# A width-three convolution by six products for four outputs in place of four products for two, in a layer on eight cores

## The chip, the cores and the metric

The kernel runs on the 8 cores of one Trainium2 chip. Each core does the same program on its own 1024 of the 8192 tokens; nothing is exchanged between cores. A core has TensorE (PE, matmuls), VectorE (DVE), ScalarE (ACT), GpSimd (POOL) and SyncE (SP, which only issues transfers here). The metric is the device time of the slowest core in microseconds.

## What is computed

The layer normalises its input, runs a convolution of width 3 from 4096 to 3072 channels, attention in blocks of 128 tokens on its three thirds, a projection back to 4096 channels, and multiplies by a gate from a router over 64 experts. Cut to what matters:

```python
xn = _layernorm(x, axis=-1)                       # x: 2 x 4096 x 4096
x_ = lax.conv_general_dilated(xn, conv_w, ...) + conv_b    # width 3, 4096 -> 3072
q, k, v = jnp.split(x_, 3, axis=-1)               # blocks of 128 tokens
qh, kh, vh = q @ wq + bq, k @ wk + bk, v @ wv + bv          # 16 heads of 64
p = softmax(causal(qh * scale @ kh^T)); o = p @ vh
s = (o @ wo + bo) @ proj_w + proj_b
g = silu(xn * w_sum + w_dense @ expert_bias)      # router, best 8 of 64
out = x + s * g
```

## The kernel before

The convolution makes two neighbouring outputs from four products. For output pairs the tokens are split into even and odd ones. The input side is done once: for each of 32 chunks of 128 input channels, TensorE transposes the normalised tile into PSUM, ScalarE copies it to SBUF (`esb`, `osb`), and VectorE and POOL make four sums or differences of 512 columns (two bits of 256 tokens) each, in bf16, into `vreg`, which lies over the normalised input. POOL makes one of the four and copies two single columns at the edges.

The filter side is streamed. There are 24 passes, one for each 128 output channels; a pass has 8 units, a unit four chunks of input channels. `prep(n)` loads the three taps of a unit (768 KB, fp32) on SP's queue into one of NF = 3 slots `fsl`, and makes the four filter planes in one of NU = 3 slots `usl`: ScalarE scales the two outer taps (one operation of 128x1024), VectorE adds and subtracts the middle tap (three of 128x512, through `stm`). `conv_unit(n)` then has 16 matmuls of 512 columns, four products for four chunks. Each product has a PSUM bank of its own; two sets of four banks alternate between passes. `prep` runs LOOK = 2 units ahead of `conv_unit` in program order.

At the end of a pass `evac_parts` combines the four banks: five parts (one on ScalarE, four on VectorE) that are handed out one per unit of the next pass (`drip`), so each stands behind the filter work of a unit in its engine's order. The result is one tile of a ring of nine, `cvr`.

The order of the passes is 0 to 8, the q product, 9 to 16, the k product, 17 to 23, the v product. The first pass runs chunk by chunk together with the input side. `proj_unit` makes 1/8 of q or k (16 matmuls of 512); q goes out to a buffer in HBM (`d_qh`) by a store on SP, and comes back before the attention. Weights wv, wo, pw are loaded on POOL's queue, with a cast, into `vreg` as pass 23 frees it. The attention (`at_s` to `at_o`, 16 half blocks) and the output projection `wo_group` follow, then the final stage, 32 pieces with gate and residual.

Every engine runs its own list in order; the lists are written out by this code, and engines wait on semaphores (`Eng.wait`). The operations on VectorE and POOL go through the helper `tt` (line 208 of the kernel before), ScalarE's through `act` (212), matmuls through `mm` (201) and `tr` (205), so rows carry these lines.

Of the kernel before, what the change touches and what calls it, by code (L numbers as in the profile page):

```python
# [12 lines left out]
D = 4096  # L13
# [3 lines left out]
NF = 3  # L17
NU = 3
LOOK = 2
UNITS = 8  # L20

B_V = 0
B_F = 131072
B_U = B_F + NF * 6144
B_CV = B_U + NU * 4096
CVR = 9
B_KH = B_CV + CVR * 2048
B_TA = B_KH + 16384
# [49 lines left out]
def build_program():  # L78
# [24 lines left out]
    d_ones = din("ones2", [2, 128])  # L103
    d_out = nc.dram_tensor("out", [8, 128, D], F32, kind="ExternalOutput").ap()
    d_qh = nc.dram_tensor("qhs", [128, 8192], BF16, kind="Internal").ap()
    d_pbs = nc.dram_tensor("pbs", [2, 32, 128], BF16, kind="Internal").ap()

    with contextlib.ExitStack() as es:
# [40 lines left out]

        xn = f32v(B_V, 8 * D).rearrange("p (j f) -> p j f", j=8)  # L150
# [13 lines left out]
        esb = [f32v(B_KH + 4160 * i, 516) for i in range(2)]  # L164
        osb = [f32v(B_KH + 4160 * i + 2080, 516) for i in range(2)]
# [20 lines left out]
        ebv = bfv(B_U, D, 64)  # L186
        pbhl = AL[64:66, B_U // 2:B_U // 2 + D]
# [22 lines left out]
        def act(out, in_, func, *toks, bias=0.0, scale=1.0, accum=None, tok=True):  # L210
            if accum is None:
# [32 lines left out]
        def ln_var(j, rows, k):  # L244
# [4 lines left out]
                       bias=t_eps[rows, :], scale=4.0)  # L249
# [18 lines left out]
        k_xen = ln_apply(8, xe, r2, ln_coef(8, r2, k), 1)[0]  # L268
        ed = PS[:, 0:64].rearrange("p (c s) -> p c s", c=NCH)
# [69 lines left out]
        def h2(a):  # L339
            return a.rearrange("p (h f) -> p h f", h=2)  # L340
# [546 lines left out]
```

How the kernel before makes its waits and increments, by code:

```python
    def wait(self, *toks):  # L48
        for t in toks:
            if t is None:
                continue
            s, v = t
            if self.got.get(s.h.name, 0) >= v:
                continue
            self.got[s.h.name] = v
            self.ops.append(lambda e, s=s, v=v: e.wait_ge(s.h, v))
# [1 line left out]
    def do(self, f, *toks, tok=False):  # L58
        self.wait(*toks)
        if not tok:
            self.ops.append(f)
            return None
        self.sem.n += 1
        self.ops.append(lambda e: f(e).then_inc(self.sem.h, 1))
        return (self.sem, self.sem.n)
# [1 line left out]
    def dma(self, sem, out, in_, *toks):  # L67
        self.wait(*toks)
        sem.n += 16
        self.ops.append(lambda e: e.dma_start(out=out, in_=in_).then_inc(sem.h, 16))
        return (sem, sem.n)
```

## Time and profile before

| | |
|---|---|
| median of 2 runs | 1243.3 us (1243.01 to 1243.59) |
| profiled execution, slowest core (core 6) | span 1243.0 us; cores 1234.9 to 1243.0 |
| PE busy | 1060.6 us, 85% |
| DVE busy | 723.1 us, 58% |
| ACT busy | 428.4 us, 34% |
| POOL busy | 166.3 us, 13% |
| chain that ended last | PE 76%, DVE 9%, DMA 8% |
| matmuls of 128x512 bf16 | 3946 recorded, mean 381 ns |

The page gives busy time per engine, the span in 40 slices with the clock that TensorE was granted, the transfers, the chain of work that ended last, and the costliest groups of instructions. Matmuls overlap, so the mean of one is longer than the distance between two. An engine's busy share is a mean over stages that differ, so the stages are read apart: loading and normalising (to 73 us), input side with the first pass (to 176), passes 1 to 23 with q and k (185 to 888), v product (to 943), attention (to 1082), final stage.

### The profile page before, as it was taken

The page shows a single profiled execution, that of the slowest core. Times are in us where ns is not written, and L with a number is a line of the kernel's source. Part 1 is how long each engine was busy: PE and PEld are TensorE (multiplying, and loading weights), DVE is VectorE, ACT ScalarE, POOL GpSimd, SP SyncE. Part 2 cuts the span into 40 slices and gives each one's busy share as a digit, 9 for nine tenths or more (in the row PEclk, how much of TensorE's full clock was granted, in tenths as well). Part 3 has the DMA queues.
Part 4 walks back from the last instruction along what each step waited for, and adds up shares of the span by engine and source line. Part 5 has one row for each costly group of instructions (what it writes and reads, how often), then busy time and mean ns, then how long its engine had stood idle before and what let it go on. Part 6 is the DMA issues. An engine that isn't in the chain of part 4 may idle for free.

```text
span 1243.0 us, 15637 instructions; the slowest of 8 cores (1234.9 to 1243.0 us)
## 1 busy us (share of the span) xinstructions
PE 1060.6 (85%) x5167; PEld 486.1 (39%) x5196; DVE 723.1 (58%) x1098; ACT 428.4 (34%) x688; POOL 166.3 (13%) x160
## 2 busy tenths in 40 slices
PE   1069989998999979999999999999953565799997
PEld 1034434443444434444444444444421343433332
DVE  7889977775665336666663566666313444354544
ACT  4764333332332323333332433333104454322221
POOL 0057740000000000000000000001200000045444
PEclk9999999998999989999999999999985666699999
DMA  9931128775666387777775667777998000167775
GB/s 288 345 104 51 52 78 255 227 230 175 229 229 204 134 250 248 229 229 228 228 229 165 227 228 229 228 229 218 196 188 144 1 1 1 69 177 226 211 223 180
DMA packets 48008, 229.44 MB, mean 185 GB/s; under 512 B 6356, under 2 KB 6644, under 8 KB 44532
## 3 DMA queue, kind: packets, MB, share of 16 engines
q1 hardware_dynamic: 42872, 213.99, 55.0%
q0 software_dynamic: 3856, 13.27, 6.4%
q10 hardware_dynamic: 1200, 1.16, 0.3%
q8 instruction: 43, 0.70, 0.2%
q14 instruction: 37, 0.30, 0.1%
HBM read 222.79 MB, written 18.89 MB: 194 GB/s over the span
## 4 chain that ended last, share of the span: by engine, by line
PE 76%; DVE 9%; DMA 8%; issue 3%; SPq 2%; ACT 2%; POOLq 0%; DVEq 0%; ACTq 0%
PE PS L201 74%; DVE AL L208 7%; DMA AL<-qhs 4%; DMA AL<-x 3%; PE PS L205 2%; SPq L70 2%; ACT AL L212 1%; DMA AL<-cw 1%; DVE tNm L653 1%; DVE AL L239 0%; ACT AL L214 0%; DVEq L56 0%; POOLq L818 0%; DVE tRr L672 0%; DVE tWmT L473 0%
## 5 line engine op out<-in xcount | busy, mean ns | idle before, releaser
L201 PE MATMUL PS<-AL 128*128 128x512 bf16 (+3 forms) x4586 | 965.9, 380 | 26.7 <-DVE AL L208 17.5
L201 PEld LDWEIGHTS PS<-AL 128*128 128x128 bf16 (+3 forms) x4608 | 427.0, 102 | 550.2 <-issue 99.3
L208 DVE TENSOR_TENSOR AL<-AL 128x512 bf16<-128x512 f32 (+1 forms) x672 | 457.0, 726 | 245.0 <-PE PS L201 205.5
L212 ACT ACTIVATE AL<-AL 128x1024 bf16<-128x1024 f32 x193 | 203.4, 1054 | 429.3 <-PE PS L201 384.2
L208 POOL TENSOR_TENSOR AL<-AL 128x512 bf16<-128x512 f32 (+1 forms) x64 | 117.6, 1838 | 328.9 <-DVE AL L208 275.6
L205 PE MATMUL PS<-tI128f,AL 128*128 128x128 f32 (+2 forms) x300 | 42.6, 283 | 72.5 <-ACT AL L212 66.6
L70 POOL DMA_DIRECT2D AL<-wv x8 | 4.3, 568 | 693.2 <-PE PS L201 693.2
L809 DVE SCALAR_TENSOR_TENSOR AL<-AL,tSc,PS 128x1024 f32<-128x1024 f32 x32 | 40.9, 1280 | 77.2 <-PE PS L201 77.2
L212 ACT ACTIVATE AL<-PS 128x512 f32<-128x512 f32 (+2 forms) x88 | 56.6, 679 | 82.1 <-DVE AL L208 32.3
L208 DVE TENSOR_TENSOR AL<-PS,AL 128x512 f32<-128x512 f32 (+1 forms) x80 | 71.9, 899 | 20.1 <-ACT AL L212 17.9
L212 ACT ACTIVATE AL<-AL,tScb 128x1024 f32<-128x1024 f32 x32 | 36.7, 1147 | 113.1 <-DVE AL L809 113.1
L205 PEld LDWEIGHTS PS<-tI128f,AL 128*128 128x128 f32 (+2 forms) x300 | 36.0, 154 | 84.4 <-issue 79.3
L214 ACT ACTIVATE AL<-PS,tNm 128x128 f32<-128x128 f32 x128 | 44.9, 378 | 58.7 <-DVE tNm L653 58.7
L205 PE MATMUL PS<-tI,AL 128*128 128x128 bf16 x128 | 15.0, 290 | 50.1 <-DVE AL L208 50.1
L239 DVE BATCH_NORM_STATS2 AL<-AL 128x6 f32<-128x512 f32 (+1 forms) x72 | 44.7, 677 | 10.2 <-DMA AL<-x 6.7
L212 ACT ACTIVATE AL<-AL,tNmh,tRh 128x1024 f32<-128x1024 f32 (+1 forms) x33 | 40.9, 1307 | 13.3 <-DVE tNmh L253 13.3
L653 DVE TENSOR_REDUCE tNm<-PS 128x4 f32<-128x512 f32 x32 | 20.6, 686 | 36.1 <-PE PS L201 36.1
L201 PE MATMUL PS<-tMask,tI 128*128 128x512 bf16 x25 | 12.5, 574 | 25.3 <-DMA AL<-qhs 23.9
L208 DVE TENSOR_TENSOR AL<-AL,PS 128x512 f32<-128x512 f32 (+1 forms) x48 | 32.7, 682 | 0.5
L205 PEld LDWEIGHTS PS<-tI,AL 128*128 128x128 bf16 x128 | 11.5, 129 | 53.6 <-issue 53.6
L315 DVE CAST AL<-AL 128x1024 bf16<-128x1024 f32 x16 | 10.9, 692 | 30.4 <-PE PS L201 30.4
L214 ACT ACTIVATION_READ_ACCUMULATOR AL<-PS,tNm 128x1 f32 x128 | 27.9, 218 | 0.0
(51 smaller groups left out, 219.2 us busy)
## 6 DMA issues: line engine op xcount, KB each, us to landing
AL<-cw SPq DMA_DIRECT2D x192, 768.0 KB, 5.2
AL<-x SPq DMA_DIRECT2D x16, 1024.0 KB, 32.7
AL<-x SPq DMA_DIRECT2D x32, 512.0 KB, 4.7
out<-AL SPq DMA_DIRECT2D x32, 512.0 KB, 5.3
AL<-pw POOLq DMA_DIRECT2D x8, 1024.0 KB, 52.3
AL<-wq SPq DMA_DIRECT2D x8, 512.0 KB, 3.8
AL<-wk SPq DMA_DIRECT2D x8, 512.0 KB, 4.0
qhs<-AL SPq DMA_DIRECT2D x1, 2048.0 KB, 9.4
```

The source lines that it names most:

```text
L70: self.ops.append(lambda e: e.dma_start(out=out, in_=in_).then_inc(sem.h, 16))
L201: return PE.do(lambda e: e.matmul(out, lhsT, rhs, start=start, stop=stop, skip_group_check=skip), *toks, tok=tok)
L205: return PE.do(lambda e: e.transpose(out, in_, ident), *toks, tok=tok)
L208: return eng.do(lambda e: e.tensor_tensor(out, a, b, op), *toks, tok=tok)
L212: return AC.do(lambda e: e.activation(out, in_, func, bias=bias, scale=scale), *toks, tok=tok)
L214: return AC.do(lambda e: e.activation(out, in_, func, bias=bias, scale=scale, accum_out=accum), *toks, tok=tok)
L239: k = DV.do(lambda e, c=c: e.bn_stats(stats[rows, s0 + 6 * c:s0 + 6 * c + 6], src[rows, 512 * c:512 * c + 512]), loads[c * len(loads) // 8 ...
L315: k1 = DV.do(lambda e: e.tensor_copy(uq[u], fq[f]), k, u_free[u], tok=True)
L653: a[n]["max"] = DV.do(lambda e, par=par, o=o: e.reduce_max(t_nm[:, o:o + 4], bS[i][par].rearrange("p (q t) -> p q t", q=4), axis=AX.X, neg ...
L809: z_tok[m] = DV.do(lambda e, i=i, t=t, sb0=sb0: e.scalar_tensor_tensor(gw[i], xg[i], t_sc[:, t:t + 1], bank(sb0 + 2, 2), ALU.mult, ALU.add ...
```

## The change

Four neighbouring outputs are now made from six products. The tokens are split four ways, so a product has 256 columns, and a unit has 24 matmuls of 256 columns. The interpolation points are 0, infinity and two symmetric pairs (`PTA`, `PTB`).

- Input side: per chunk ScalarE has five operations (two copies of 512 columns, two scaled ones of 256 into the single buffer `tT`, one for edge columns), VectorE eight `scalar_tensor_tensor` of 256 columns, through a PSUM bank `bM` and an SBUF tile `m13`, and POOL two additions of 512.
- Filter side: per unit ScalarE has two operations of 128x1024 and one of 128x512 (the middle tap scaled in place, `zb`), POOL one addition of 128x1024 (`ke`), VectorE two operations of 128x1024 (`ev` plus and minus the middle tap). There are four load slots (NF), three slots `esl` for the half sums.
- Evacuation: six parts, ten operations of 256 columns on VectorE and three on ScalarE. Two sets of three banks alternate.
- q stays in SBUF (`qh`, no store); banks of `proj_unit` rotate among three; the weights of v come over SP's queue and are converted by ScalarE and VectorE; pw comes in four quarters; the mask is loaded late on POOL's queue.

```diff
+            f, u, e = n % NF, n % NU, n % NE
             if kind == "conv":
                 k = SY.dma(S(f"sF{f}"), fsl[f].rearrange("p t f -> p (t f)"), d_cw[p, g], *f_free[f])
                 us = usl[u].rearrange("p v c f -> p v (c f)")
-                k1 = act(us[:, 0::3, :], fsl[f][:, 0::2, :], AF.Copy, k, u_free[u], scale=2.0)
-                st = stm[n % 2]
-                k2 = tt(DV, st, fsl[f][:, 0, :], fsl[f][:, 2, :], ALU.add, k)
-                tt(DV, us[:, 1, :], st, fsl[f][:, 1, :], ALU.add, k2, u_free[u], tok=False)
-                k3 = tt(DV, us[:, 2, :], st, fsl[f][:, 1, :], ALU.subtract)
+                g20, g02 = fsl[f][:, 0:2, :], fsl[f][:, 1::-1, :]
+                ev, zb = esl[e], fsl[f][:, 2, :]
+                zz = zb.unsqueeze(1).to_broadcast([128, 2, 512])
+                kh_ = act(ev, g20, AF.Copy, k, e_free[e], scale=0.5)
+                kz = act(zb, zb, AF.Copy, scale=PTA)
+                ke = tt(GP, ev, ev, g02, ALU.add, kh_, k)
+                kc = act(us[:, 4:6, :], g20, AF.Copy, *u_free[u], scale=3.0)
+                tt(DV, us[:, 0:2, :], ev, zz, ALU.add, ke, kz, *u_free[u], tok=False)
+                ku = tt(DV, us[:, 2:4, :], ev, zz, ALU.subtract)
+                f_free[f] = [ke, kc, ku]
+                e_free[e] = ku
+                u_ready[n] = [kc, ku]
...
+                for v in range(6):
+                    k = mm(PS[:, 512 * setb + 256 * v:512 * setb + 256 * v + 256], usl[u][:, v, cc, :],
+                           vreg[:, v, c, :], c == 0 and v % 2 == 0, c == NCH - 1,
+                           tok=(cc == 3 and v == 5), skip=True)
...
+                k_ta = act(tT[:, 0, :], bE[:, 256:512], AF.Copy, k_v[c - 1][1] if c else None, scale=-2.5)
+                k_c5 = act(X13, bO.rearrange("p (a f) -> p a f", a=2), AF.Copy, k_to)
+                k_t0 = act(tT[:, 1, :], bO[:, 0:256], AF.Copy, scale=-2.5)
...
+                k_g1 = tt(GP, tT, tT, X03, ALU.add, k_t0)
+                k_v0 = tt(GP, vreg[:, 4:6, c, :], tT, Xsh, ALU.add, k_g1, k_ed2)
...
+            def d2():
+                st["w"] = stt(P[3], tb[:, 256:512], 4.0, P[0], ALU.mult, ALU.subtract, st["d2"])
+                st["v1"] = tt(DV, tb[:, 256:512], tb[:, 256:512], P[0], ALU.subtract, st["w"])
+                st["y1"] = act(of4(cvr[i], 1), b8(tb[:, 256:512]), AF.Identity, st["v1"], *cv_free[i],
+                               bias=t_cbT[:, p:p + 1], scale=2.0 * PTA)
...
-                if kind == "q":
-                    k_qsp = SY.dma(S("sQS"), d_qh, kh.rearrange("p c t -> p (c t)"), ke)
...
-        for kc in range(8):
-            k_wv = GP.dma(S("sWV"), wvb[kc], d_wv[128 * kc:128 * kc + 128, :], k_unit23[0])
...
+            if s == 0:
+                k_mk = GP.dma(S("sC3"), t_mask4, d_mask4, *f_free[0], *f_free[1], *f_free[2], *f_free[3])
```

How the order on the engines changes is read from the two programs. First VectorE in a pass of the middle, before: filter operations are 128x512, and what carries PS is a part of the evacuation.

```order
L208 TENSOR_TENSOR AL<-AL 128x512 x15
L208 TENSOR_TENSOR AL<-PS,AL 128x512
L208 TENSOR_TENSOR AL<-AL 128x512 x3
L208 TENSOR_TENSOR AL<-PS,AL 128x8x64
L208 TENSOR_TENSOR AL<-AL 128x512 x3
L208 TENSOR_TENSOR AL<-AL,PS 128x512
L208 TENSOR_TENSOR AL<-AL 128x512 x3
L208 TENSOR_TENSOR AL<-AL,PS 128x8x64
```

The same place in the changed program (line 216 is its `tt`, 527 the evacuation's helper):

```order
L216 TENSOR_TENSOR AL<-AL 128x1024 x8
L216 TENSOR_TENSOR PS<-PS,AL 128x256
L527 SCALAR_TENSOR_TENSOR AL<-PS,tCbh,AL 128x256
L216 TENSOR_TENSOR AL<-AL 128x1024 x2
L216 TENSOR_TENSOR PS<-PS,AL 128x256
L216 TENSOR_TENSOR AL<-PS,AL 128x256
L216 TENSOR_TENSOR AL<-AL 128x1024 x2
L527 SCALAR_TENSOR_TENSOR PS<-AL,PS 128x256
L216 TENSOR_TENSOR AL<-AL,PS 128x256
```

The three filter operations of a unit have become two of double width, with both inputs in AL, which is SBUF; one evacuation operation per unit has become two of half width, each with an input in PS.

Second POOL, before, from the end of the first pass on:

```order
L375 COPY AL<-tEdge 128x1
L377 COPY AL<-tEdge 128x1
L208 TENSOR_TENSOR AL<-AL 128x2x256
L70 DMA AL<-wv 128x1024 x8
L70 DMA AL<-wo 128x1024 x8
L70 DMA AL<-pw 128x4096 x8
```

and in the changed program:

```order
L216 TENSOR_TENSOR AL<-AL 128x512
L216 TENSOR_TENSOR AL<-AL 128x2x256
L216 TENSOR_TENSOR AL<-AL 128x1024 x183
L75 DMA AL<-wo 128x1024 x8
L75 DMA AL<-pw 128x1024 x8
L75 DMA AL<-mask 128x512
L642 MEMSET AL 64x4096
```

POOL had no operation in passes 1 to 23 and now has 183 of 128x1024 there, all ahead of its transfers; the mask stands behind wo and the first quarter of pw.

Third ScalarE in a pass, before and then changed:

```order
L212 ACTIVATE AL<-AL 128x2x512 x8
L212 ACTIVATE AL<-PS,tCbT 128x512
```

```order
L220 ACTIVATE AL<-AL 128x1024
L220 ACTIVATE AL<-PS 128x512
L220 ACTIVATE AL<-PS,tCbT 128x256
L220 ACTIVATE AL<-AL 128x1024
L220 ACTIVATE AL<-AL 128x512
L220 ACTIVATE AL<-AL 128x1024 x2
L220 ACTIVATE AL<-AL 128x512
L220 ACTIVATE AL<-AL 128x1024 x2
L220 ACTIVATE AL<-AL 128x512
L220 ACTIVATE AL<-AL 128x1024
L220 ACTIVATE AL<-AL,tCbT 128x8x32
```

One operation per unit has become three, and the row with 128x8x32 (y1) is a part of the evacuation that reads what VectorE wrote three rows of its own order before.

## Rows read from the trace of the kernel before

**Rows 1.** Busy time by stage: length, then us and instructions per engine, clock, DMA.

```profile
core 6: us, PE busy (x) PEld busy (x) DVE busy (x) ACT busy (x) POOL busy (x), PEclk, DMA share, GB/s
...
73.00:176.00 103.00, 95.21 (x504) 46.13 (x504) 100.56 (x122) 41.96 (x72) 75.83 (x94) 1.00 0.17 54
...
185.00:888.00 703.00, 688.93 (x3173) 311.89 (x3178) 419.97 (x694) 225.79 (x237) 12.73 (x24) 0.99 0.71 220
888.00:943.00 55.00, 28.45 (x129) 12.60 (x130) 8.20 (x12) 5.46 (x9) 0.54 (x1) 0.81 1.03 185
943.00:1082.00 139.00, 81.63 (x667) 53.27 (x674) 60.88 (x96) 68.66 (x288) 0.00 (x0) 0.63 0.15 34
1082.00:1243.00 161.00, 152.77 (x626) 54.04 (x638) 77.38 (x64) 38.00 (x33) 74.93 (x32) 0.99 0.66 196
```

**Rows 2.** Timeline of a middle pass, ScalarE and VectorE: start us, us, instruction [idle before].

```profile
508.70 1.06 ACT L212 ACTIVATE AL<-AL 128x1024 bf16<-128x1024 f32 x1 [2.40 <-PE PS L201]
512.15 1.06 ACT L212 ACTIVATE AL<-AL 128x1024 bf16<-128x1024 f32 x1 [2.40 <-PE PS L201]
515.60 1.06 ACT L212 ACTIVATE AL<-AL 128x1024 bf16<-128x1024 f32 x1 [2.40 <-PE PS L201]
...
501.80 1.90 DVE L208 TENSOR_TENSOR AL<-AL 128x512 bf16<-128x512 f32 x3 [1.56 <-PE PS L201]
```

**Rows 3.** Timeline, TensorE after two holes, and SP's store ahead of the first.

```profile
438.00 0.33 SPq L70 DMA_DIRECT2D qhs<-AL  x1
...
451.76 0.59 PE L201 MATMUL PS<-AL 128*128 128x512 bf16 x1 [8.28 <-DVE AL L208]
...
942.64 0.58 PE L201 MATMUL PS<-tMask,tI 128*128 128x512 bf16 x1 [23.94 <-DMA AL<-qhs]
```

**Rows 4.** First pass: line 208 by engine (min/median/max ns), its busy time, one collision.

```profile
L208 DVE TENSOR_TENSOR AL<-AL x120: 675/680/1530, 73.4 to 174.7; 128x512 bf16<-128x512 f32 x112, 128x512 f32<-128x512 f32 x8
...
L208 POOL TENSOR_TENSOR AL<-AL x32: 1259/1312/1490, 73.5 to 170.3; 128x512 bf16<-128x512 f32 x32
...
73.40:175.40 102.00, 99.96 (x121) 42.70 (x32) 1.00 0.17 53
...
104.33 1.26 POOL L208 TENSOR_TENSOR AL<-AL 128x512 bf16<-128x512 f32 x1 [0.20 <-POOL AL L377]
...
104.61 1.53 DVE L208 TENSOR_TENSOR AL<-AL 128x512 bf16<-128x512 f32 x1
```

**Rows 5.** Matmuls of 256 columns in the output projection: group, then timeline.

```profile
L201 PE MATMUL PS<-AL 128*128 128x256 bf16 x256 | 37.9, 322 | 3.9 <-DVE AL L208 3.9
...
1010.06 3.15 PE L201 MATMUL PS<-AL 128*128 128x256 bf16 x14 [0.95 <-DVE AL L208]
...
1016.45 1.72 PE L201 MATMUL PS<-AL 128*128 128x256 bf16 x14
```

**Rows 6.** Groups by form: count, busy us, mean ns, idle before: prices of the nearest operations.

```profile
L212 ACT ACTIVATE AL<-AL 128x1024 bf16<-128x1024 f32 x192 | 202.8, 1057 | 429.3 <-PE PS L201 384.2 <-DMA AL<-cw 45.1
...
L212 ACT ACTIVATE AL<-PS 128x512 f32<-128x512 f32 x64 | 35.0, 596 | 55.5 <-DVE AL L208 32.3 <-PE PS L205 17.2 <-PE PS L201 4.1
...
L212 ACT ACTIVATE AL<-PS,tBoT 128x256 bf16<-128x256 f32 x16 | 7.6, 473 | 32.1 <-PE PS L201 32.1
...
L208 DVE TENSOR_TENSOR AL<-AL,tRr 128x1024 bf16<-128x1024 f32 x16 | 19.6, 1225 | 1.7
...
L733 DVE TENSOR_SCALAR AL<-PS,tBoT 128x256 bf16<-128x256 f32 x16 | 7.7, 484 | 33.2 <-PE PS L201 33.2
```

**Rows 7.** Final stage by line, min/median/max ns: POOL's addition, VectorE's operation beside it.

```profile
L208 POOL TENSOR_TENSOR AL<-AL x32: 2337/2342/2346, 1089.6 to 1237.7; 128x1024 f32<-128x1024 f32 x32
...
L809 DVE SCALAR_TENSOR_TENSOR AL<-AL,tSc,PS x32: 1279/1280/1281, 1082.2 to 1232.1; 128x1024 f32<-128x1024 f32 x32
```

**Rows 8.** Timeline: a wait of VectorE for itself, a hand-over from VectorE to ScalarE.

```profile
875.94 0.69 DVE L208 TENSOR_TENSOR AL<-AL 128x512 bf16<-128x512 f32 x1 [0.17 <-DVE AL L208]
...
1140.23 1.28 DVE L809 SCALAR_TENSOR_TENSOR AL<-AL,tSc,PS 128x1024 f32<-128x1024 f32 x1 [2.07 <-PE PS L201]
...
1141.60 1.15 ACT L212 ACTIVATE AL<-AL,tScb 128x1024 f32<-128x1024 f32 x1 [3.33 <-DVE AL L809]
```

**Rows 9.** Transfers by source: issuing queue, count, size of each, median us to landing.

```profile
AL<-wq SPq DMA_DIRECT2D x8, 512.0 KB, 3.8
...
AL<-wv POOLq DMA_DIRECT2D x8, 256.0 KB, 14.4
AL<-wo POOLq DMA_DIRECT2D x8, 256.0 KB, 23.1
```

More of the change, by code:

```diff
@@ L15 @@
 EPS = 1e-5
-NF = 3
+ROOT = 0.5 ** 0.5
+PTA = ROOT
+PTB = 2.0 * ROOT
+NF = 4
 NU = 3
+NE = 3
 LOOK = 2
@@ L380, in build_program @@
[L380 to L389 removed]
+                X0, X2 = xc[i][:, 0:256], xc[i][:, 257:513]
@@ new lines, in build_program, with two @@
+                X1, X3 = xc[i][:, 513:769], xc[i][:, 770:1026]
+                def two(first, step):
+                    return xc[i][:, first:first + 2 * step].rearrange("p (a f) -> p a f", a=2)[:, :, 0:256]
+                X02, X13 = two(0, 257), xc[i][:, 512:1026].rearrange("p (a f) -> p a f", a=2)[:, :, 1:257]
+                X03 = bass.AP(X0.tensor, X0.offset, [X0.ap[0], [770, 2], [1, 256]])
+                Xsh = bass.AP(X0.tensor, X0.offset + 1, [X0.ap[0], [768, 2], [1, 256]])
+                Xed = bass.AP(X0.tensor, X0.offset + 256, [X0.ap[0], [513, 2], [1, 1]])
@@ new lines, in proj_unit @@
+            dst, bias, sc = (qh, t_bqT, 0.125) if kind == "q" else (kh, t_bkT, 1.0)
+            for h in range(2):
+                b = pj["at"] % 3
+                pj["at"] += 1
+                PE.wait(*pj["free"][b])
+                for kc in range(8):
+                    k = mm(bank(setb + b), uq[u][:, 128 * kc:128 * kc + 128],
+                           cvr[(cv0 + kc) % CVR][:, 512 * h:512 * h + 512],
+                           kc == 0, kc == 7, *cv_tok[cv0 + kc], tok=(kc == 7))
+                ke = act(dst[:, g, 512 * h:512 * h + 512], bank(setb + b), AF.Identity, k, k_bq,
+                         bias=bias[:, g:g + 1], scale=sc)
+                pj["free"][b] = [ke]
@@ L534, in proj_unit @@
+            u_free[u] = [k]
+            if g == UNITS - 1:
+                for kc in range(8):
+                    cv_free[(cv0 + kc) % CVR] = [k]
             return ke
@@ L788, in build_program @@
             load(m)
-        PE.wait(last["exp"], a[NHB - 2]["exp"], last["pts"], last["o"], *k_ao[3], k_eb, k_pb)
+        PE.wait(last["exp"], a[NHB - 2]["exp"], last["pts"], last["o"], *k_ao[3], k_eb)
         DV.wait(last["s"], rd["sc"])
@@ L870, in _prep @@
         m = dict(common)
[L871 to L872 removed]
+        m["x"] = cont(np.concatenate([xs[r::4] for r in range(4)], 0).reshape(8, 128, D))
+        m["xe"] = cont(np.concatenate([right, left], 0))
         maps.append(m)
@@ L883 @@
         y = np.asarray(r["out"]).reshape(1024, D)
-        out[c, 0::2] = y[:512]
-        out[c, 1::2] = y[512:]
+        for q in range(4):
+            out[c, q::4] = y[256 * q:256 * q + 256]
     return out.reshape(2, 4096, D)
```

372 lines of the change are left out of this document (182 added, 190 removed).

## The prediction

> **What bounds the kernel now.** I read the table by stage first, because the share of busy time over the whole span mixes six stages. In the stage of passes 1 to 23 with the q and k products (185 to 888 us) TensorE is busy 688.93 of 703 us, VectorE 419.97, ScalarE 225.79, and POOL only with the issue of transfers [rows 1]. So TensorE is the bound there, and the other engines follow it. The timeline gives the beat: ScalarE's conversion for a unit comes at 508.70, 512.15 and 515.60 us, 3.45 us apart, and is released by a matmul each time; VectorE's three operations for a unit take 1.90 us [rows 2]. A pass of 8 units is 8 x 3.45 = 27.6 us. Only two large holes are left: 8.28 us at 451.76, where the weights of pass 9 come late behind the store of the queries on SP, and 23.94 us at 942.64, where the scores wait for the queries to be read back [rows 3].
>
> The stage of the first pass (73 to 176 us) looks different: there VectorE is the one that never rests, 100.56 of 103 us [rows 1], and here the reader should look at single operations. VectorE's 120 tensor-tensor operations have a median of 680 ns but a maximum of 1530, and sum to 99.96 us [rows 4]. Operations overlap by some 0.08 us (three take 1.90 us, so one costs 0.605 [rows 2]), so 120 would need 72.6 us. The other 27.4 us, over POOL's 32 operations in the same stretch, are 0.86 us for each. The pair in the timeline shows it: POOL's operation runs from 104.33 for 1.26 us, VectorE's next starts at 104.61 and takes 1.53 us in place of 0.68 [rows 4]. A VectorE operation with two inputs in SBUF stands still while POOL's operation streams: 0.85 us for 128x512.
>
> **The change, step by step.** *TensorE.* A unit becomes 24 matmuls of 256 columns with weights of their own in place of 16 of 512. The output projection has such matmuls: one lasts 322 ns in the mean, and late in a group 14 take 1.72 us, so they follow each other every 0.108 us; at the start of the same group, at the half clock, 14 take 3.15 us, 0.218 each [rows 5]. A unit is 2.6 us, a pass 20.8: TensorE alone would give back 6.8 us a pass, 156 us over 23 passes.
>
> *ScalarE.* Per unit two 128x1024 (1057 ns) and one 128x512 (596 ns) [rows 6]: 2.7 us. Just above TensorE, below what follows.
>
> *VectorE.* Per unit two tensor-tensor operations of 128x1024, both inputs in SBUF, one repeated by a stride of zero; the attention's normalisation is exactly that form, 1225 ns [rows 6]. Less the overlap of 0.08, the two cost 2.28 us. Ten evacuation operations of 128x256 per pass replace four of 128x512; the nearest row has 484 ns [rows 6], 0.40 with the overlap, so 0.8 us for each of the five parts that VectorE runs. These read one input in PSUM.
>
> *POOL.* Per unit one tensor-tensor of 128x1024 fp32. In the final stage this form takes 2342 ns, all 32 within 9 ns, and VectorE's operations with one PSUM input beside it show 1279 to 1281 ns [rows 7]: those do not meet POOL. Alone POOL could hold a unit of 2.5 us.
>
> *The two together.* VectorE's pair has both inputs in SBUF, so the pair and POOL's operation exclude each other, as in the first pass. What does a 128x1024 operation of POOL hold? From below, twice 0.85 = 1.70 us; from above 0.85 plus all by which it is longer, 2.34 - 1.26 = 1.08, so 1.93 us. I take 1.93, since POOL's part outside the hold should not grow with the tile. A unit then needs 2.28 + 1.93 = 4.21 us (3.98 at the lower bound) and TensorE waits: 33.7 us a pass, where 27.6 stood.
>
> The Trainium skill (SBUF — State Buffer, section "SBUF: two separate sides") says that the pair of ports which VectorE and GpSimd share is an exclusive lock, held for the whole instruction, also against a VectorE operation with two SBUF inputs. By that the unit would be 2.28 + 2.34 = 4.62 us. The trace agrees on the exclusion and not on its length: 0.85 of 1.26 us [rows 4].
>
> Two things come on top. The evacuation's third part makes ScalarE write one output (y1) from a value that VectorE makes only after the pair of that unit; ScalarE's next first copy stands behind it in order, and POOL behind that. So once a pass nobody uses the ports for VectorE's two operations (0.8 and a self-wait of 0.17 [rows 8]), y1 (0.4), the copy (1.06), POOL's start before it holds (0.28, 104.33 to 104.61) and three hand-overs of 0.1 (1141.51 to 1141.60 [rows 8]): 2.9 us. The other four parts, 3.2 us, hide behind POOL's hold or do not; I take half, 1.6. **A pass: 33.7 + 2.9 + 1.6 = 38.2 us** (31.8 + 2.9 = 34.7 to 39.8). 23 passes: +10.6 each, **+244 us** (+163 to +281). During q and k, which stay 27.6 us each, the planes of two units are made ahead, two units less after each: **-17** (-8 to -17).
>
> *First pass.* Per chunk of 128 input channels POOL now has two operations of 128x512 through one buffer tT, which ScalarE refills only when the second is done. The ring: hand-over 0.1, ScalarE 256 columns (0.37), 512 (0.49), 256 (0.47) from 473 and 596 ns less overlap [rows 6], hand-over 0.1, POOL 1.26, its self-wait 0.20 [rows 4], POOL 1.26: 4.25 us. Each fourth chunk adds POOL's operation for a unit, some 1.2 us beyond ScalarE's copies, and 1.6 for VectorE's pair in POOL's way. (4 x 4.25 + 2.8) / 4 = 4.95 us a chunk, 158 for 32, where 102 stood [rows 4]; with 3 for the longer copies ahead of the first chunk, **+59** (+34 if the ring alone counts, +75 if the whole pair and POOL's whole operation add). VectorE's eight operations, 8 x 0.40 = 3.2 us a chunk, lie inside the ring.
>
> *Queries and tail.* The queries stay in SBUF: the hole of 8.28 goes, **-8**. From the last matmul of pass 23 (about 888.4) to the scores were 54.2 us: evacuation 4, v product 27.6, the hole. After: v's weights come over SP in eight transfers like wq's (3.8 us each, four slots [rows 9]) and four of them wait for the conversion of the others, so v starts some 8 us after the pass, and the scores at 37: **-17** (0 to -24). The mask is now a transfer on POOL's queue behind wo and a quarter of pw. Eight transfers of wv and eight of wo landed there in the median 14.4 and 23.1 us after issue [rows 9], so I put the mask, behind 16 such ones that start as the pass ends, 25 to 35 us after it, hidden by the v product; without that cover the whole 17 is gone. Attention (139 us at a mean clock of 0.63) and the final stage (161) keep their work [rows 1].
>
> The sum, against the profiled span of 1243.0, which the median of 1243.3 matches: 1243 + 244 - 17 + 59 - 8 - 17 = **1504 us**. Bounds: 1243 + 163 - 17 + 34 - 8 - 24 = 1391 and 1243 + 281 - 8 + 75 - 8 = 1583.
>
> **Rivals.** *A, faster.* POOL's long operation does not hold VectorE up: its accesses fall into the gaps. Then ScalarE and VectorE (2.28 + 10 x 0.40 / 8 = 2.8) set the unit: 22.4 a pass, 24 with part of the ScalarE chain, 23 x -3.6 = -83; with +34, -8 and -17: 1169 us. For it: only 128x512 operations of POOL were seen beside VectorE. Against it: each of the 32 cost 0.86 on average. It decides if POOL's hold is below some 0.5 us; at 0.5 the unit is 2.8, a pass 26.9 with its extras, and the gain of 16, the two holes and the lead after q and k pay for the first pass: no change.
>
> *B, the clock falls.* TensorE will work 2.6 of 4.8 us, 55%; in the attention stage it is busy 81.63 of 139 us and the mean clock is 0.63 [rows 1]. At 1.2 GHz a unit is 24 x 0.218 = 5.2 us, a pass 41.6, 23 x 14 = 322: 1582 us. Against it: at that clock TensorE is busy all the time, as in the 64 matmuls of the output projection, whose later rows are at full speed [rows 5].
>
> *C, the hold is the whole instruction* (this is the page's rule above): POOL's 2.34 us counts in full, 4.62 a unit, 41.5 a pass, +320: 1580 us. Against it the 0.85 of 1.26.
>
> **Numbers.** The sum as worked out: 0.67. B 0.11, C 0.08, A 0.10, and 0.04 for a hold near 0.5 us, which ends within 2%, about what a measurement of this kernel can tell from no change. Slower 0.67 + 0.11 + 0.08 = 0.86, same 0.04, faster 0.10. The likeliest alone has 1391 to 1583; leaving out A, the even case and little at both ends gives 1390 to 1595.
>
> **What would show it.** In the changed profile the busy share of TensorE in the passes should fall to some 55%, its waits should name VectorE, VectorE's 128x1024 operations should be of two kinds, near 1.2 us and near 3.1, and POOL's a mix of 2.34 and more; one pass should last 38 us and the first stage 160. If VectorE's pair stays at 1.2 us each, A holds. If the clock row falls in the passes, B. If the long kind is near 3.6 us, C. Scores that wait for the mask break the tail's term.

## The result and the profile after

The changed kernel takes 1607.7 us (1605.7 to 1609.7) where the kernel before takes 1243.3: a ratio of 1.292, with an interval of 1.290 to 1.295. It is slower, as forecast, but by 364 us and not by 261, and the time lies above the upper end of the range, 1595. The profiled execution has a span of 1603.8 us. From here on line 209 is a matmul, 213 a transpose, 216 a tensor-tensor operation and 220 a ScalarE activation.

The page of the changed kernel, busy times and three of its groups (busy us, mean ns, then the idle time before them and what ended most of it):

```profile
span 1603.8 us, 20471 instructions; the slowest of 8 cores (1599.1 to 1603.8 us)
...
PE 999.9 (62%) x6703; PEld 671.1 (42%) x6732; DVE 1169.8 (73%) x1217; ACT 754.2 (47%) x1221; POOL 727.7 (45%) x341
...
L209 PE MATMUL PS<-AL 128*128 128x256 bf16 (+3 forms) x6122 | 913.4, 321 | 392.4 <-DVE AL L216 335.9
L216 POOL TENSOR_TENSOR AL<-AL 128x1024 f32<-128x1024 f32 (+2 forms) x288 | 698.3, 2431 | 800.4 <-ACT AL L220 578.6
L216 DVE TENSOR_TENSOR AL<-AL 128x1024 bf16<-128x1024 f32 (+1 forms) x401 | 798.4, 2041 | 172.2 <-POOL AL L216 129.4
```

TensorE, which hardly rested in the passes (688.93 of 703 us busy [rows 1]), now stands 335.9 us in waits for this line of VectorE, which makes the filter planes. To see why VectorE is late, take six passes in the middle, from the evacuation of pass 1 to that of pass 7. They are 243.60 us, so 40.6 us a pass. Here are the stage, VectorE's and GpSimd's instructions of line 216 (minimum, median, maximum in ns; these two rows are from 300 to 590 us), VectorE's first groups in the six passes with their busy us and mean ns, and its one kind of wait:

```profile
312.20:555.80 243.60, 156.20 (x1164) 122.82 (x1165) 216.92 (x158) 128.58 (x163) 135.56 (x48) 0.83 0.49 156
...
L216 DVE TENSOR_TENSOR AL<-AL x115: 1205/1212/3381, 299.3 to 586.3; 128x1024 bf16<-128x1024 f32 x115
L216 POOL TENSOR_TENSOR AL<-AL x56: 2345/2870/3417, 298.3 to 580.0; 128x1024 f32<-128x1024 f32 x56
...
L216 DVE TENSOR_TENSOR AL<-AL 128x1024 bf16<-128x1024 f32 x98 | 202.0, 2113 | 26.1 <-POOL AL L216 26.1
L216 DVE TENSOR_TENSOR PS<-PS,AL 128x256 f32<-128x256 f32 x12 | 5.0, 418 | 0.0
...
DVE AL L216 <- POOL AL L216: 26.1, 6, 4.3
```

VectorE is at work 216.92 of 243.6 us and waits 26.1 us in six waits, one per pass: it has become the bound. (The window cuts a few instructions at its edges; 96 belong to six passes.) Its plane instructions are of two kinds. Over the whole trace 229 of 400 of this form last about 1.21 us (16 of them belong to the attention), and 155 last over 2.5 us with a median of 3.36. The pair of lines below shows the second kind. VectorE's two instructions from 702.48 on take 6.66 us together, each of them beside a sum of GpSimd:

```profile
702.48 6.66 DVE L216 TENSOR_TENSOR AL<-AL 128x1024 bf16<-128x1024 f32 x2
...
702.02 2.75 POOL L216 TENSOR_TENSOR AL<-AL 128x1024 f32<-128x1024 f32 x1 [3.55 <-ACT AL L220]
705.64 2.42 POOL L216 TENSOR_TENSOR AL<-AL 128x1024 f32<-128x1024 f32 x1 [0.87 <-ACT AL L220]
```

So a sum holds VectorE up by 3.36 - 1.21 = 2.15 us, of the 2.34 it lasts when nothing disturbs it [rows 7].

Where the 100 us beyond the forecast lie, from the spans of both traces, cut at the last matmul of pass 0, the last of pass 23, the first scores and the first product of the final stage:

| stretch | before, us | after, us | change | forecast | off by |
|---|---|---|---|---|---|
| start and first pass | 183.5 | 264.4 | +81 | +59 | +22 |
| passes 1 to 23, q, k | 706.5 | 993.8 | +287 | +219 | +68 |
| pass 23 to scores | 52.6 | 69.2 | +17 | -17 | +34 |
| attention | 138.9 | 137.1 | -2 | 0 | -2 |
| final stage | 161.5 | 139.3 | -22 | 0 | -22 |

### The profile page after: what moved, and what is told of

The parts are those of the page before. It is cut to its first block, busy times and chain, and to the rows that moved or that the text cites. A ratio compares the mean times of both kernels' runs of the same rounds, so it can differ in the third digit from the quotient of the medians.

```text
span 1603.8 us, 20471 instructions; the slowest of 8 cores (1599.1 to 1603.8 us)
## 1 busy us (share of the span) xinstructions
PE 999.9 (62%) x6703; PEld 671.1 (42%) x6732; DVE 1169.8 (73%) x1217; ACT 754.2 (47%) x1221; POOL 727.7 (45%) x341
## 4 chain that ended last, share of the span: by engine, by line
DVE 35%; PE 30%; issue 13%; POOL 8%; ACT 6%; DMA 5%; DVEq 1%; ACTq 0%; POOLq 0%; SPq 0%
DVE AL L216 28%; PE PS L209 28%; POOL AL L216 8%; ACT AL L220 6%; PE PS L213 2%; DVE AL L247 2%; DMA AL<-wv 2%; DMA AL<-rw 2%; DVE AL L527 1%; DMA AL<-cw 1%; DVE AL L701 1%; DVE PS L216 1%; DVEq L61 1%; DVE PS L527 0%; DVE PS L411 0%
## 5 line engine op out<-in xcount | busy, mean ns | idle before, releaser
L209 PE MATMUL PS<-AL 128*128 128x256 bf16 (+3 forms) x6122 | 913.4, 321 | 392.4 <-DVE AL L216 335.9
L216 POOL TENSOR_TENSOR AL<-AL 128x1024 f32<-128x1024 f32 (+2 forms) x288 | 698.3, 2431 | 800.4 <-ACT AL L220 578.6
L216 DVE TENSOR_TENSOR AL<-AL 128x1024 bf16<-128x1024 f32 (+1 forms) x401 | 798.4, 2041 | 172.2 <-POOL AL L216 129.4
L209 PEld LDWEIGHTS PS<-AL 128*128 128x128 bf16 (+3 forms) x6144 | 614.2, 108 | 690.9 <-issue 494.7
L220 ACT ACTIVATE AL<-AL 128x1024 bf16<-128x1024 f32 (+4 forms) x615 | 497.7, 869 | 339.5 <-PE PS L209 163.7
L220 ACT ACTIVATE AL<-PS 128x512 f32<-128x512 f32 (+4 forms) x177 | 90.0, 557 | 144.4 <-PE PS L213 90.3
L220 ACT ACTIVATE AL<-AL,tScb 128x1024 f32<-128x1024 f32 x32 | 36.8, 1151 | 90.1 <-DVE AL L851 90.1
L411 DVE SCALAR_TENSOR_TENSOR AL<-PS,AL 128x256 bf16<-128x256 f32 (+1 forms) x192 | 69.4, 416 | 3.4
L222 ACT ACTIVATE AL<-PS,AL 128x128 f32<-128x128 f32 x128 | 44.9, 378 | 33.3 <-DVE AL L701 33.3
L216 DVE TENSOR_TENSOR AL<-PS,AL 128x1024 f32<-128x1024 f32 (+1 forms) x56 | 48.7, 870 | 1.1 <-PE PS L209 1.1
L213 PE MATMUL PS<-tI,AL 128*128 128x128 bf16 x128 | 14.4, 281 | 51.1 <-DVE AL L216 51.1
L411 DVE SCALAR_TENSOR_TENSOR PS<-PS,AL 128x256 f32<-128x256 f32 x64 | 24.3, 425 | 20.3 <-ACT AL L220 20.3
```

Source lines behind the costliest of these rows:

```text
L209: return PE.do(lambda e: e.matmul(out, lhsT, rhs, start=start, stop=stop, skip_group_check=skip), *toks, tok=tok)
L213: return PE.do(lambda e: e.transpose(out, in_, ident), *toks, tok=tok)
L216: return eng.do(lambda e: e.tensor_tensor(out, a, b, op), *toks, tok=tok)
L220: return AC.do(lambda e: e.activation(out, in_, func, bias=bias, scale=scale), *toks, tok=tok)
L222: return AC.do(lambda e: e.activation(out, in_, func, bias=bias, scale=scale, accum_out=accum), *toks, tok=tok)
L411: return DV.do(lambda e: e.scalar_tensor_tensor(out, a, s, b, ALU.mult, ALU.add), *toks, tok=tok)
```

## The experiments

Each kernel ran beside the kernel before on the same chip; the times below are its ratio to that kernel, and that ratio times 1243.3 us.

### What VectorE and GpSimd exclude each other by

The first two runs take the exclusion away in two ways. One writes ScalarE's scaled middle tap to a PSUM bank, so that VectorE reads one operand from there (the scaling also moves behind ScalarE's third operation, and a load slot comes free without waiting for VectorE):

```
-                kz = act(zb, zb, AF.Copy, scale=PTA)
...
+                zi = 6 if n < UNITS + LOOK else 6 + n % 2
+                kz = act(bank(zi), zb, AF.Copy, *z_free(zi), scale=PTA)
+                zz = bank(zi).unsqueeze(1).to_broadcast([128, 2, 512])
```

> The changed kernel with the scaled middle tap written to a PSUM bank, so that neither of VectorE's two 128x1024 instructions of a unit reads both operands from SBUF. If VectorE and GpSimd exclude each other only where VectorE takes two operands from SBUF: no 128x1024 of VectorE above 1.5 us, a pass of 26 to 30 us in place of 40.5 (VectorE 8 x 2.4 + 4.9, ScalarE 8 x 2.8 + 1.6), 1340 us (1290 to 1390). Rival, the long instructions come from something else (the clock, ScalarE's order, GpSimd's traffic on any operand): they stay near 3.4 us and the time near 1600.

The other gives the sum to VectorE:

```
-                ke = tt(GP, ev, ev, g02, ALU.add, kh_, k)
+                ke = tt(DV, ev, ev, g02, ALU.add, kh_, k)
```

> The changed kernel with GpSimd's 128x1024 sum of a unit given to VectorE, nothing else. If GpSimd's hold of 2.15 us is the cost: VectorE has three instructions of 1.21 us a unit and none above 1.5, a pass of 8 x 3.63 + 4.9 and part of the y1 bubble = 34 to 37 us, 1490 us (1450 to 1540). Rival, VectorE's own count of work bounds the pass and GpSimd only helps: 8 x (3.36 + 2 x 1.21) + 4.9 = 51 us a pass, over 1800.

Ratios 1.0855 (1.082 to 1.089), 1350 us, and 1.1706 (1.167 to 1.174), 1455 us. VectorE's and GpSimd's instructions in a middle stretch, minimum, median, maximum in ns, first with the tap in PSUM, then with the sum on VectorE:

```profile
L216 DVE TENSOR_TENSOR AL<-AL,PS x152: 420/1214/1222, 299.2 to 589.6; 128x1024 bf16<-128x1024 f32 x143, 128x256 f32<-128x256 f32 x9
L216 POOL TENSOR_TENSOR AL<-AL x72: 2343/2361/2376, 298.5 to 589.4; 128x1024 f32<-128x1024 f32 x72
```

```profile
L216 DVE TENSOR_TENSOR AL<-AL x180: 1212/1219/1227, 300.3 to 589.6; 128x1024 bf16<-128x1024 f32 x120, 128x1024 f32<-128x1024 f32 x60
```

With one operand in PSUM the longest plane instruction is 1222 ns, though GpSimd's sums run beside it as before, and those too are back from a median of 2870 to 2361. A pass falls from 40.5 to about 30 us. Handing VectorE half as much work again also makes the kernel faster: three instructions of 1.22 us beat two of which one waits 2.15; a pass is about 35 us. The bound was thus neither VectorE's work nor GpSimd's speed, but the two standing in each other's way. The Trainium skill (SBUF — State Buffer, section "Who interferes with whom") says that a VectorE instruction with at most one SBUF input, outside its two-port performance modes, does not contend with GpSimd, and one with two SBUF inputs does with a GpSimd instruction that reads SBUF. The longest plane instruction of 1222 ns here, and of 3381 ns in the changed kernel, agree.

The third run puts the exclusion into the kernel before, where no instruction of VectorE depends on the added sum:

```
+                if UNITS + LOOK <= n < 9 * UNITS:
+                    k_pp[0] = tt(GP, pp, pp, pp, ALU.add, k1, k_pp[0])
```

> The kernel before with one GpSimd sum of 128x1024 in FP32 added to each of 62 units of passes 1 to 8, which reads and writes a buffer of its own and feeds nobody. If the exclusion is between engines and needs no shared data: VectorE's three instructions of a unit gain up to the 2.15 us that such a sum holds, less the slack that VectorE has in a pass (27.6 - 8 x 1.9 - 5 = 7 us of it): 8 x 2.15 - 7 = 10 us a pass at the most over 7.75 passes, 1243 + 40 to 80 = 1283 to 1323. Rival, VectorE waits in the changed kernel for GpSimd's result and not for its port: 1243.

Ratio 1.030 (1.024 to 1.037), 1281 us: +37, just under the low end. In 200 us of passes 1 to 8 (line 210 is the tensor-tensor operation there):

```profile
L210 DVE TENSOR_TENSOR AL<-AL x144: 675/691/2406, 199.5 to 398.9; 128x512 bf16<-128x512 f32 x96, 128x512 f32<-128x512 f32 x48
L210 POOL TENSOR_TENSOR AL<-AL x48: 1891/1920/2448, 200.3 to 399.6; 128x1024 f32<-128x1024 f32 x48
...
200.00:400.00 200.00, 175.22 (x776) 76.50 (x775) 179.36 (x211) 55.13 (x56) 95.78 (x48) 0.96 0.58 190
```

A sum whose result nobody reads lengthens VectorE's instructions from 0.68 to up to 2.41 us and fills VectorE from 131.68 us (the kernel before, same window) to 179.36. That settles that the lengthening is not a wait for GpSimd's data. The 144 instructions in the first row are together some 63 us longer than at 0.68 us each, which is 1.3 for each of the 48 sums. That is less than 2.15 for two reasons. This sum reads one buffer twice and lasts 1.89 us where nothing disturbs it, so that a VectorE instruction that stands ready when it comes loses 1.70 us (2.38 in place of 0.68); and many instructions come later in a sum, while six of the sums lengthen none.

The fourth run asks what a hold depends on:

```
+                tt(GP, ev[:, 0, :], ev[:, 0, :], g02[:, 0, :], ALU.add, kh_, k, tok=False)
+                ke = tt(GP, ev[:, 1, :], ev[:, 1, :], g02[:, 1, :], ALU.add)
```

> The changed kernel with GpSimd's 128x1024 sum as two sums of 128x512. If a sum holds VectorE by 0.85 us per 128x512 as in the first pass of the kernel before: 2 x 0.85 = 1.70 in place of 2.15, 3.6 us off a pass, 1525 us (1500 to 1550). Rival, the hold is nearly the whole instruction at this size and depends on the columns: 2 x 1.1 and a start of 0.2 us more, 1600 to 1650.

Ratio 1.2711 (1.268 to 1.274), 1580 us: between the two, and on neither's numbers.

```profile
L216 DVE TENSOR_TENSOR AL<-AL x113: 1208/2282/2296, 298.7 to 571.8; 128x1024 bf16<-128x1024 f32 x113
L216 POOL TENSOR_TENSOR AL<-AL x110: 1259/2246/2255, 299.8 to 566.7; 128x512 f32<-128x512 f32 x110
```

A half holds 2.28 - 1.21 = 1.07 us, and twice that is 2.14: the hold goes with the columns, and 0.19 us of the instruction stays outside it at either size (1.26 - 1.07, 2.34 - 2.15). The rival was right about the hold. What it missed is that more of VectorE's instructions come late in a hold when holds are short. In six passes 84 of 96 halves lengthen an instruction, as 42 of 48 whole sums do, but 24 of the 84 by only 0.35 to 0.86 us. The lengthening is 12.7 us a pass where it is 14.4 in the changed kernel, and a pass is 39.2 us where it is 40.6.

### What the rest of a pass is made of

The ScalarE instruction y1 stands ahead of the next copies in ScalarE's order and waits for VectorE. It was moved one unit later (from the evacuation's third part to its fourth):

```
             def d3():
+                st["y1"] = act(of4(cvr[i], 1), b8(tb[:, 256:512]), AF.Identity, st["v1"], *cv_free[i],
+                               bias=t_cbT[:, p:p + 1], scale=2.0 * PTA)
```

> The changed kernel with ScalarE's y1 instruction put one unit later in its order, behind the next unit's three copies. If ScalarE's 6.2 us wait for y1 in each pass holds up the next half copies and with them GpSimd and VectorE: 2.9 us (the bubble of the prediction) to 6.2 us off each of 23 passes, 1607 - 67 to - 140 = 1465 to 1540. Rival, the held-up work is behind VectorE's queue anyway (the exclusion sets the pass, and copies wait in their three buffers): within 10 us of 1607.

Ratio 1.2517 (1.249 to 1.254), 1556 us: -51, short of the 67 expected. VectorE's waits over the same six passes:

```profile
DVE AL L216 <- POOL AL L216: 13.3, 7, 2.5
```

26.1 us became 13.3, 4.35 a pass became 2.2, and the pass went from 40.6 to 38.5: the bubble is real, and moving y1 takes half of it.

The next run halves TensorE's work: it leaves out the products of every second input chunk in passes 1 to 23, and makes all planes as before:

```
+                if n >= UNITS and cc % 2:
+                    continue
```

> The changed kernel with every second input chunk left out of the convolution products of passes 1 to 23 (TensorE has half the work in each of them, all filter planes are still made). If the exclusion on VectorE and GpSimd sets the pass of 40.5 us: 8 x (2.42 + 2.15) + 1.6 + a y1 bubble of 2.3 explain it without TensorE, passes stay at 39.5 to 40.5, 1585 to 1607 us. Rival, TensorE's half clock (0.82 of full in the passes) holds back ScalarE's third copy and through it the sum: passes of 38 us and less, 1550 or lower.

Ratio 1.2885 (1.285 to 1.293), 1602 us. Its stage, in the order of the columns above:

```profile
312.20:555.80 243.60, 108.64 (x575) 70.49 (x573) 216.93 (x157) 128.83 (x162) 133.86 (x49) 0.65 0.46 155
```

TensorE's granted clock falls to 0.65 of full, from 0.83, with half the products, and VectorE's busy time is the same to 0.01 us; passes stay at 40.7. The mean clock does lie between its two levels (1.2 and 2.4 GHz) in the changed kernel, as rival B had it, but it costs nothing there: with half the products, at a still lower clock, a pass is as long.

### Start, first pass, tail and final stage

The start, with a semaphore of its own for the 16 KB of projection bias:

```
-        AC.dma(S("sC1"), t_pb, d_pb)
...
+        k_pb = AC.dma(S("sPBL"), t_pb, d_pb)
...
-        k = act(t_pbh, t_pb, AF.Copy, k_c1)
+        k = act(t_pbh, t_pb, AF.Copy, k_pb)
```

> The changed kernel with a semaphore of its own for the 16 KB load of the projection bias, so that its copy on ScalarE, ahead of all normalisation, no longer waits for the 1 MB of router weights. If that moved wait is what starts the first pass late: its first transposes come 12 to 18 us sooner (73 to 78 us and not 85 to 91), 1593 us. Rival, the loads of x set the start anyway: no change, 1607.

Ratio 1.282 (1.269 to 1.295): the interval is too wide for a verdict of its own, the traces decide. ScalarE's copy of the bias, in the changed kernel, then here:

```profile
35.28 0.31 ACT L220 ACTIVATE AL<-AL 32x128 bf16<-32x128 f32 x1 [19.80 <-DMA AL<-rw]
```

```profile
15.32 0.29 ACT L220 ACTIVATE AL<-AL 32x128 bf16<-32x128 f32 x1
```

The copy comes 20 us sooner, and the evacuation of pass 0 reaches its second step at 248.8 us in place of 265.9: 17 us.

The first pass, with VectorE's two plane instructions of a unit put two chunks later:

```
-                    prep(c // 4 + LOOK)
+                    planes = []
+                    prep(c // 4 + LOOK, planes)
+                if c % 4 == 2:
+                    planes.pop()()
```

> The changed kernel with VectorE's two filter-plane instructions put two chunks later in the first pass, so that they do not stand and wait there for GpSimd's sum with the transforms of the next chunk behind them. If that wait is what makes a chunk 5.45 us: some 3 us off each of 8 units, 1607 - 20 to - 25 = 1585. Rival, the transforms and GpSimd's own two sums of a chunk set the pace: 1600 to 1607.

Ratio 1.2744 (1.268 to 1.281), 1584 us. The plane instructions in the first pass (91 to 239 us), before this edit and with it:

```profile
L216 DVE TENSOR_TENSOR AL<-AL 128x1024 bf16<-128x1024 f32 x16 | 32.3, 2061 | 27.0 <-POOL AL L216 27.0
```

```profile
L216 DVE TENSOR_TENSOR AL<-AL 128x1024 bf16<-128x1024 f32 x18 | 27.9, 1592 | 8.5 <-POOL AL L216 8.5
```

Of the 27.0 us, 8.5 lie ahead of the first chunk and stay with the edit. The other 18.5 are six waits of 2.9 to 3.3 us, one at the pair of a unit, with the transforms of the next chunk queued behind it; they are gone, and the pairs are shorter too. Pass 0 now ends 26.7 us sooner (the same step of its evacuation at 239.2).

The tail, with the v weights converted after the evacuation of pass 23. The edit does two things more: it drops two loads and conversions that the changed kernel issues twice (it has ten, for eight tiles of weights), and it sends the loads of wo and the projection behind the conversions:

```
+        for x in range(UNITS):
+            prep(len(stream) - UNITS + x)
...
+        GP.wait(*k_wvb)
```

> The changed kernel with the conversions of the v weights put behind the whole evacuation of pass 23 on ScalarE and VectorE, each issued once, and the loads of wo and of the projection behind them. If the evacuation stood behind conversions that waited for their loads: scores start 35 to 50 us after the last matmul of pass 23 and not 69, 1575 to 1590 us. Rival, the v weights come late whatever the order, and their conversions now only follow: within 5 us of 1607.

Ratio 1.2796 (1.274 to 1.285), 1591 us. ScalarE at the end of pass 23 in the changed kernel:

```profile
1269.04 1.06 ACT L220 ACTIVATE AL<-AL 128x1024 bf16<-128x1024 f32 x1 [20.14 <-DMA AL<-wv]
1278.72 1.06 ACT L220 ACTIVATE AL<-AL 128x1024 bf16<-128x1024 f32 x1 [8.63 <-DMA AL<-wv]
1288.76 1.06 ACT L220 ACTIVATE AL<-AL 128x1024 bf16<-128x1024 f32 x1 [8.98 <-DMA AL<-wv]
1292.40 1.06 ACT L220 ACTIVATE AL<-AL 128x1024 bf16<-128x1024 f32 x1 [2.58 <-DMA AL<-wv]
1293.36 0.58 ACT L220 ACTIVATE AL<-PS 128x512 f32<-128x512 f32 x1
```

The last row is the first step of the evacuation of pass 23, whose matmuls ended at 1258.2: it stands behind four conversions that wait for their loads one after the other. With the edit, the scores start 47.5 us after the last matmul (1264.6 to 1312.1) and not 69.2. A load of v weights takes 3.8 us in the median there and 9.6 in the changed kernel. How much each of the three things gives was not separated.

The final stage was tried on the kernel before, with a bias product 64 rows deep in rows 64 to 127, first in its group, where it was 2 rows deep and last:

```
+                mm(bank(sb0 + h), t_ones[64:128, :], ebv[64:128, c0:c0 + 512], True, False)
...
-                s_tok[m] = mm(bank(sb0 + h), t_ones[64:66, :], pbhl[:, c0:c0 + 512], False, True,
-                              tok=(h == 1))
```

> The kernel before with one thing of the changed one: the bias product of the last stage is 64 rows deep (62 of them zero), in rows 64 to 127, and stands first in its group beside the expert product in rows 0 to 63, where it was 2 rows deep and last. A piece of the last stage is 4.83 us there and 4.1 in the changed kernel. If this product explains it, because products in the two halves of the rows run side by side: 2 x 0.32 us off each of 32 pieces, 1243 - 20 = 1223 (1219 to 1228). Rival, the shorter pieces come of the order of tokens or of the projection weights in four parts: 1243.

Ratio 0.980 (0.977 to 0.983), 1218 us: 25 us faster than the kernel before by this edit alone. TensorE there:

```profile
1091.93 0.39 PE L200 MATMUL PS<-AL,tWmT 64*128 64x512 bf16 x1
1091.93 0.39 PE L200 MATMUL PS<-AL,tOnes 64*128 64x512 bf16 x1
1092.15 0.38 PE L200 MATMUL PS<-AL,tWmT 64*128 64x512 bf16 x1
1092.16 0.38 PE L200 MATMUL PS<-AL,tOnes 64*128 64x512 bf16 x1
1092.46 3.63 PE L200 MATMUL PS<-AL 128*128 128x512 bf16 x16
```

The bias product starts with the expert product, within 10 ns, and a piece is 4.1 us. The Trainium skill (TensorE: Matmul & The Clock Gate, section "Part 3: Packing small matmuls — row/col tiling") says that products that take up different tiles of the array can run concurrently in it; these rows agree. The depth and the place of the bias product were changed together, and the run does not show whether the place alone would do.

### All edits together

> The four single edits together: scaled middle tap in PSUM, the bias load with its own semaphore, the v weights' conversions behind pass 23's evacuation, y1 one unit later. If they are independent: 1352 - 15 - 15 - 23 x 2.9 to 5.3 = 1200 to 1255, beside 1243 of the kernel before. Rival, with the exclusion gone the y1 wait is hidden by TensorE's work: 1320.

Ratio 0.9748 (0.972 to 0.978), 1212 us: the changed kernel is faster than the kernel before, once the middle tap is in PSUM and the three orders are mended. A pass is 25.0 us, against 27.6 before. But it also has the cheaper bias product of the final stage, with which alone the kernel before takes 1218 us (ratio 0.977 to 0.983); against that, the six products gain nothing that is clear of the noise yet. The same with the planes of the first pass later:

> The four edits together, and the filter-plane instructions of the first pass two chunks later. If the stall is there without the exclusion too (2.97 us of VectorE, 5.1 of TensorE at one unit): 1214 - 15 to - 25 = 1190 to 1199. Rival: 1214.

Ratio 0.960 (0.958 to 0.962), 1193 us, 25 less than the kernel before with the cheaper bias product. The middle passes of the first of these two, in the order of the columns above:

```profile
312.20:555.80 243.60, 215.50 (x1761) 169.74 (x1764) 200.83 (x271) 191.98 (x250) 162.14 (x70) 0.99 0.76 240
```

All five engines are busy side by side now, and TensorE's clock is back at 0.99.

## Why the prediction was off, step by step

**The mechanism was right.** VectorE's pair and GpSimd's sum exclude each other, TensorE waits for VectorE, and rival A (1169 us) is out: nothing falls into gaps. The two kinds of VectorE instruction came at 1.21 and 3.36 us where 1.2 and 3.1 were named.

**A pass: 38.2 forecast, 40.6 measured, +2.4 x 23 = +55 us.** The pairs alone were right: 18.2 forecast, 8 x 2 x 1.21 - 16 overlaps of 0.08 = 18.1 measured. Two terms were mis-sized.
- *Holds and y1 bubble.* These belong together. Forecast were 8 holds of 1.93, 15.4 us, and 1.9 of the bubble beside VectorE's own two operations in it (its terms add up to 3.0 and not 2.9). A hold is 2.15, but only seven of eight sums meet VectorE (42 of the 48 in six passes): 14.4. The eighth runs in the bubble, where VectorE waits 4.34 us for it once in every pass. Together that is 18.7, **+1.4**. The rows of one such wait:

```profile
331.81 0.42 DVE L216 TENSOR_TENSOR AL<-AL,PS 128x256 f32<-128x256 f32 x1
332.32 0.51 ACT L220 ACTIVATE AL<-AL,tCbT 128x256 bf16<-128x256 f32 x1 [7.95 <-DVE AL L216]
332.74 3.97 ACT L220 ACTIVATE AL<-AL 128x1024 f32<-128x1024 f32 x5
333.98 4.76 POOL L216 TENSOR_TENSOR AL<-AL 128x1024 f32<-128x1024 f32 x2 [7.77 <-ACT AL L220]
336.57 3.25 DVE L216 TENSOR_TENSOR AL<-AL 128x1024 bf16<-128x1024 f32 x1 [4.34 <-POOL AL L216]
```

VectorE ends its operation, y1 and then the half copy follow on ScalarE, GpSimd's first sum runs from 333.98 for 2.35 us, and only then can VectorE go on. The forecast counted 0.28 us of this sum, up to where its hold begins, as if VectorE could start its pair there; but the pair needs the sum's result. Moving y1 gave 2.1 us back.

- *Evacuation, 1.6 and 0.97 in the bubble, as half of 3.2 was taken to hide behind holds:* ten instructions a pass of about 0.42 with overlap are 3.5, and a wait of VectorE for itself 0.1. Five of the 42 holds were some 0.7 shorter, so well under 1 us a pass was hidden. **+1.0.** GpSimd mostly runs beside the pair, not beside the evacuation.

**How the hold was misread.** Of the collision at 104.33 [rows 4], 0.85 us were taken as the hold and 0.41 of GpSimd's 1.26 as outside it, and 2.34 - 0.41 gave 1.93. But the 1.26 was not GpSimd's own time. An earlier instruction of VectorE was still running when the addition started, until 104.69, and in all 32 collisions of that pass the addition ends 0.90 us after the end of such an instruction: VectorE held GpSimd up as well. A second one, with the earlier instruction and the one held up in one row:

```profile
124.42 1.46 POOL L208 TENSOR_TENSOR AL<-AL 128x512 bf16<-128x512 f32 x1
124.29 2.14 DVE L208 TENSOR_TENSOR AL<-AL 128x512 bf16<-128x512 f32 x2 [0.17 <-PE PS L201]
```

GpSimd takes 1.46 us here, and VectorE's second instruction loses 0.85 us again. Where a sum met nothing, its time and the loss of a VectorE instruction that stood ready differ by 0.19 us in all three forms: 2.34 and 2.15, 1.26 and 1.07 (halves), 1.89 and 1.70 (the sum that feeds nobody). With 0.19 for 0.41 the forecast of the hold would have been 2.15. How long the addition of the first pass takes undisturbed, the trace of the kernel before does not show. Rival C, the whole instruction, was a little nearer (2.34 against 2.15). Its 1580 us and rival B's 1582 were the nearest of all forecasts by luck: B's mechanism had no part in the time, and C had the other terms as they stood.

**The lead after q and k, -17, did not come.** The two passes around q with q last 36.9 + 68.7 = 105.6 us, around k 36.8 + 75.5 = 112.3; two passes and a product of 27.6 would be 108.6. That is -3 and +4, +18 against the forecast. With the +2.4 per pass it makes the +68 of the table, to within 5 us. The trace shows why, though no run tests it. At the end of the q product, which is at 622.2:

```profile
616.00 1.57 ACT L220 ACTIVATE AL<-AL 128x1024 f32<-128x1024 f32 x2
617.25 2.35 POOL L216 TENSOR_TENSOR AL<-AL 128x1024 f32<-128x1024 f32 x1 [34.88 <-ACT AL L220]
619.84 4.52 DVE L216 TENSOR_TENSOR AL<-AL 128x1024 bf16<-128x1024 f32 x2 [4.73 <-ACT AL L220]
624.50 0.71 PE L209 MATMUL PS<-AL 128*128 128x256 bf16 x5 [2.28 <-DVE AL L216]
```

The two units ahead are ahead in program order. In time the first copies of the next pass start 6 us before the product ends, behind its outputs in ScalarE's list; the planes of one unit then take until 624.4, and TensorE waits 2.28 us for the first of them. The same 2.28 us stand after the k product.

**Start and first pass, +59 forecast, +81 measured.** The step that failed is that the change was read for what it adds to the chunk and not for what it puts ahead of the chunks: the copy of the bias on ScalarE stood after the first pass, now stands before the normalisation of all eight token tiles, and waits for a semaphore that also counts the router weights. That was worth 17 us. The pace of the chunks was forecast at 4.95 us and is about 5.4. Its larger part beyond GpSimd's ring was seen as VectorE's pair in GpSimd's way; the run shows instead VectorE standing some 3 us a unit in the pair's wait with the next chunk's transforms behind it. The two make about 30 us, more than the 22 of the table; what takes the rest back was not looked for.

**The tail, -17 forecast, +17 measured.** The last matmul of pass 23 in the kernel before ends at 890.0 and not at 888.4, which is 1.6 of the 34 us. The prediction counted the loads and conversions of the v weights, but not that the conversions stand ahead of pass 23's evacuation in ScalarE's and VectorE's order. It also took eight loads for the ten that are issued. A load took 9.6 us in the median and not the 3.8 of wq [rows 9], beside the wo and projection loads on GpSimd's queue; with those behind it, 3.8. The run that mends all three gives 22 of the 34 us back; most of the rest is still the wait for loads (TensorE stands 16.17 us before the v product, where 8 were forecast). The mask, which was named as the danger, did not delay the scores here; with all edits together they wait 2.8 us for it.

**The final stage was said to keep its work, and gained 22 us.** The diff showed the bias product made 64 rows deep in the other half of the rows and moved to the front; it was read as a change of layout. The run on the kernel before shows it is the whole gain and more (25 us).

**Rival B, the clock:** its mean fell to 0.83 in the passes and had no part in their length, by the run with half the products.

## What to carry to other kernels

Before giving GpSimd a share of VectorE's work, look at where VectorE's operands lie: with both in SBUF, GpSimd's time is added to VectorE's, and with one in PSUM it came free here, which is 258 us. Size a hold from an instruction of GpSimd that met nothing, since VectorE lengthens GpSimd's too, and from a VectorE instruction that stood ready. Ask of a wait whether it is for a port or for a result: in the bubble the sum counted whole. And for each wait that a diff moves, ask what it counts besides its own load, and what stands behind it on its engine.

## What the runs showed that was not expected

- GpSimd is held too: its sum lasts 2.34 us alone and up to 3.42 beside VectorE's pair, so the loss is on both sides.
- Two products of 64 rows in rows 0 to 63 and 64 to 127 start within 10 ns of each other, so that a bias product can cost nothing: 25 us over 32 pieces, more than the 20 worked out from 2 x 0.32 us.
- With half the products TensorE's granted clock went from 0.83 to 0.65 and the time by less than 0.5%: in this kernel, bound elsewhere, the low clock is a result, not a cause.
